# Routed feed-forward behind a graph layer: row buffers held until the tile is sent, and the gate product on VectorE

## The chip, the cores and the metric

One core of a Trainium2 chip runs the whole program. The metric is the device time of one execution in microseconds (us). The kernel before took 460.23 us, the median of three runs (459.99 to 460.5).

## What is computed

A graph attention layer over 4096 nodes is followed by a mixture of 8 experts, of which each node uses the best 2. Cut to what matters:

```
x = x + relu(softmax(where(adj > 0, leaky(left_i + right_j), -inf)) @ layernorm(x))
xt = layernorm(x)                                    # 4096 x 128
w, idx = top2(softmax(xt @ Wr + br)), renormalised
xe = layernorm(xt) * ln_g[e] + ln_b[e]
y[e] = gelu(xe @ W1[e] + b1[e]) @ W2[e] + b2[e]      # 128 -> 512 -> 128
x = x + sum over the 2 chosen experts of w * y[e]
```

## The kernel before, in words

**Graph part.** The nodes are worked in 8 groups of 512. After each group comes its "post" work: sum, relu, two layer norms, router logits, top 2, rank within the expert, slot. GpSimd then scatters, with indirect DMAs, each token's row twice into `routed_rows` in DRAM, in regions by expert (`scatter`, L503, two DMAs for each of a group's 4 row blocks). A payload row has 130 words: 128 values, the destination row of the result (column D) and the gate (column D+1).

**Expert part.** 39 tiles of 256 routed rows (`NT`), run by `steps` on each engine: tiles 0 to 15 written out, a loop of 8 tiles per turn, and the rest written out. Tiles 0 to 15 hold rows of the first 7 groups alone; the last group's post work is done between the first tiles ("between" lists of each engine). For tile t, with q = t mod 8:

- SyncE, `rows_in` (L390): reads the tile's place from a table, loads 256 rows into `xs[q % 4]`. From tile 4 on it first waits for `row_info` of tile t-4. Its queue also writes padding rows: `pads` (L373), 3 regions ahead of the load of tile 12, 3 ahead of 13 and 2 ahead of 14, from the time `pads_known` is set; ahead of tile 16 it waits until pads, table and all scatters are done.
- TensorE, in step t: `rows_T` of tile t+2 (two transposes, L1334), `up` of t+1 (12 matmuls, L1348), `down` of t (16 matmuls, L1387). `rows_T` waits for the load, and for `x_low` of the tile ahead of it. It is the first work of a step, so what stands behind it on TensorE waits with it.
- ScalarE, in step t: `gelu` of t (L751), `turn_out` of t+2 (L739, L742), `gate` of t-1 (L758, two instructions, one for each 128 rows). Ahead of step 6 it has `post_exp` of the last group, with a table load each way.
- VectorE, in step t: `info` of t (L1166, L1167: copies destination and gate of the tile out of `xs`, after waiting for `sent[q]` of tile t-8), `out_y` of t-1 (L1175), `fetch_w1` and `low_part` of t+2 (L1151, L1152, L1158). The last group's post work stands between these; the slots and the copied tokens (L922 to L966) ahead of step 7.
- GpSimd, `send` (L579): waits for `y_gated`, runs a one-element instruction (`carry_wait`, L494), then two indirect DMAs into `results` (L583), each adding 16 to `sent[q]`. Ahead of tile 4's send stands `last_rows` (`ROWS_AT = 4`): it waits for the last group's slots and tokens and issues that group's 8 scatters (L505).

At the end SyncE loads the results in pieces, VectorE adds the two results and x (L1217, L1222), SyncE stores. The first piece's adds stand ahead of VectorE's steps 37 and 38, the others behind the last `out_y`.

Of the kernel before, what the change touches and what calls it, by code (L numbers as in the profile page):

```python
# [21 lines left out]
U32 = mybir.dt.uint32  # L22
# [7 lines left out]
P = 128  # L30
N = 4096
# [34 lines left out]
LAST = (NT - 1) // UNROLL  # L66
XS = 4
PADS = E * REGION
# [34 lines left out]
def build(nc, x, adj, context, W_common, w_left, b_left, w_right, b_right,  # L103
          Wr, br, ln_g, ln_b, W1, b1, W2, b2, out):
    ctx = ExitStack()
    with ctx:
        def sb(name, shape, dt=FP32):
            return ctx.enter_context(nc.sbuf_tensor(name, shape, dt))

        def sem(name):  # L110
            return ctx.enter_context(nc.semaphore(name))
# [67 lines left out]
        hold = sb("hold", [P, 1])  # L179
        dest = sb("dest", [P, T, 2])  # L180
        pay = sb("payload", [P, IT, 2, PW])
# [14 lines left out]
        pad_at = sb("pad_rows", [P, E], I32)  # L196
        dq = sb("tile_dest", [P, UNROLL, 2], U32)
        gq = sb("tile_gate", [P, UNROLL, 2])
        yo = sb("y_out", [P, UNROLL, 2, D])
# [56 lines left out]
        h_ps, h_gelu, spares_set, spares_out = sem("h_ps"), sem("h_gelu"), sem("spares_set"), sem("spares_out")  # L256
        y_ps, y_added, y_gated, row_info = sem("y_ps"), sem("y_added"), sem("y_gated"), sem("row_info")
        sent = [sem(f"result_sent{k}") for k in range(UNROLL)]
# [37 lines left out]
        def shifted(h, q, d):  # L296

            return h + (q + d) // UNROLL, (q + d) % UNROLL

        def exists(h, q):  # L300

            return not (isinstance(h, int) and not 0 <= UNROLL * h + q < NT)
# [4 lines left out]
        def _(sp):  # L307
# [82 lines left out]
            def rows_in(h, q):  # L390
                if not (isinstance(h, int) and UNROLL * h + q < XS):
                    sp.wait_ge(row_info, UNROLL * h + (q + 1 - XS))
                at = sp.value_load(table[0:1, 1, bass.ds(UNROLL * h + q, 1)], min_val=0, max_val=PADS + (SPARE - 1) * TR)
                sp.dma_start(xs[:, q % XS], routed_rows[bass.ds(at, TR)].rearrange("(a p) w -> p a w", p=P)).then_inc(xs_ld[q % XS], 16)
# [30 lines left out]
        def _(pool):  # L425
# [14 lines left out]
            for t, pattern, base, mult in ((iota8[:], [[1, E]], 0, 0), (region0[:], [[REGION, E]], 0, 0), (carry[:], [[REGION, E]], 0, 0),  # L440
# [12 lines left out]

            nc.gpsimd.iota(padt[:, :, D], pattern=[[P, 2 * E]], base=2 * N + TR * E, channel_multiplier=1,
                           allow_small_or_imprecise_dtypes=True).then_inc(spares_set, 1)
# [57 lines left out]
            def destinations(g, done=None):  # L513
                own(nc.gpsimd.tensor_copy(pay[:, :, :, D], dest[:, bass.ds(IT * g, IT)]))
                pool.wait_ge(xn_ready, g + 1)
                pool.wait_ge(slot_ok, g + 1)
                carry_wait(g if done is None else done)

            def post(g):

                if g:
                    scatter(g - 1, 0)
                    scatter(g - 1, 1)
                add_to_x(g)
                if g == 2:
                    pool.wait_ge(spares_out, 16)
                    nc.gpsimd.iota(padt[:, :, D], pattern=[[P, 2 * E]], base=2 * N, channel_multiplier=1,
                                   allow_small_or_imprecise_dtypes=True).then_inc(consts, 1)
                if g:
                    scatter(g - 1, 2)  # L530
                post_moments(g, 0)
                if g:
                    scatter(g - 1, 3)
                    pool.wait_ge(scattered, 16 * 2 * IT * g)
                if g == G - 2:
                    nc.gpsimd.memset(held[:, 5:6], 0.0).then_inc(early_out, 1)
                post_moments(g, 1)
                for e in range(2 * (g - W1_GROUP), 2 * (g - W1_GROUP) + 2):
                    if 0 <= e < E:
                        low_w1(e)  # L540
                destinations(g)
# [37 lines left out]
            def send(h, q):  # L579
                pool.wait_ge(y_gated, UNROLL * h + (q + 1))  # L580
                carry_wait(UNROLL * h + (q + G - (1 if isinstance(h, int) and UNROLL * h + q < ROWS_AT else 0)))
                for a in range(2):
                    pool.indirect_dma_start(out=results, out_offset=bass.IndirectOffsetOnAxis(ap=dq[:, q, a:a + 1], axis=0),  # L583
                                            in_=yo[:, q, a], in_offset=None).then_inc(sent[q], 16)
# [4 lines left out]
        def _(act):  # L589
# [164 lines left out]

            def gate(h, q):
                act.wait_ge(y_added, UNROLL * h + (q + 1))
                for a in range(2):
                    last = nc.scalar.activation(yo[:, q, a], yb[:, q % 2, a], ACT.Copy, scale=gq[:, q, a:a + 1])  # L758
                last.then_inc(y_gated, 1)

            act.wait_ge(table_ok, 1)
# [5 lines left out]
            def step(h, q):  # L767
                gelu(h, q)
                if exists(h, q + 2):
                    turn_out(*shifted(h, q, 2))  # L770
                if exists(h, q - 1):
                    gate(*shifted(h, q, -1))

# [3 lines left out]
            steps(act, step, between)  # L777
            gate((NT - 1) // UNROLL, (NT - 1) % UNROLL)

        @block.vector  # L780
        def _(dve):
# [378 lines left out]

            def info(h, q):

                if not (isinstance(h, int) and h == 0):
                    dve.wait_ge(sent[q], 32 * h)
                dve.wait_ge(xs_ld[q % XS], 16 * (UNROLL // XS) * h + 16 * (q // XS + 1))
                nc.vector.tensor_copy(dq[:, q], xs[:, q % XS, :, D])  # L1166
                nc.vector.tensor_copy(gq[:, q], xs[:, q % XS, :, D + 1]).then_inc(row_info, 1)  # L1167

            def out_y(h, q):

                e = dve.value_load(table[0:1, 0, bass.ds(UNROLL * h + q, 1)], min_val=0, max_val=E - 1)
                dve.wait_ge(y_ps, UNROLL * h + (q + 1))
                if not (isinstance(h, int) and UNROLL * h + q < 2):
                    dve.wait_ge(y_gated, UNROLL * h + (q - 1))
                nc.vector.tensor_tensor(yb[:, q % 2], ps[:, psY[q % 2], 0:2 * D].rearrange("p (a d) -> p a d", a=2),  # L1175
                                        b2_row[:, bass.ds(e * D, D)].unsqueeze(1).broadcast_to([P, 2, D]), ALU.add).then_inc(y_added, 1)

            def first_w1():
# [19 lines left out]
            def step(h, q):  # L1198
                info(h, q)
                if exists(h, q - 1):  # L1200
                    out_y(*shifted(h, q, -1))
                if exists(h, q + 2):
                    e = fetch_w1(*shifted(h, q, 2))
                    low_part(*shifted(h, q, 2), e)

            def serve(*at):
# [17 lines left out]
            steps(dve, step, between)  # L1224
            out_y(LAST, NT - UNROLL * LAST - 1)
            for n in range(1, len(PIECES)):
                add_pair(n)
                add_rows(n)
# [201 lines left out]
```

## Time and profile before

| what | value |
|---|---|
| median of the runs | 460.23 us |
| the profiled execution's own time | 461.11 us |
| its span | 459.3 us |
| TensorE busy | 422.8 us (92%) |
| VectorE busy | 342.8 us (75%) |
| ScalarE busy | 321.0 us (70%) |
| GpSimd busy | 238.8 us (52%) |
| mean granted TensorE clock | 0.984 |

All times of day below are us from the span's start. The profiled execution lies 0.88 us above the median of the runs, and 1.8 us above its own span; that part lies around the span. In the rows, PE is TensorE, PEld its weight loads, DVE VectorE, ACT ScalarE, POOL GpSimd; SPq is SyncE's queue. The expert part begins near 296 us.

### The profile page before, as it was taken

The page shows a single profiled execution, that of the slowest core. Times are in us where ns is not written, and L with a number is a line of the kernel's source. Part 1 is how long each engine was busy: PE and PEld are TensorE (multiplying, and loading weights), DVE is VectorE, ACT ScalarE, POOL GpSimd, SP SyncE. Part 2 cuts the span into 40 slices and gives each one's busy share as a digit, 9 for nine tenths or more (in the row PEclk, how much of TensorE's full clock was granted, in tenths as well). Part 3 has the DMA queues.
Part 4 walks back from the last instruction along what each step waited for, and adds up shares of the span by engine and source line. Part 5 has one row for each costly group of instructions (what it writes and reads, how often), then busy time and mean ns, then how long its engine had stood idle before and what let it go on. Part 6 is the DMA issues. An engine that isn't in the chain of part 4 may idle for free.

```text
span 459.3 us, 11783 instructions
## 1 busy us (share of the span) xinstructions
PE 422.8 (92%) x3672; PEld 418.4 (91%) x3673; DVE 342.8 (75%) x1044; ACT 321.0 (70%) x617; POOL 238.8 (52%) x435
## 2 busy tenths in 40 slices
PE   2979999999999999999999999989898999999940
PEld 1879999999999999989999999989888999999930
DVE  0999989799788787878787898977677455455652
ACT  1259984973884965684875863478988988989830
POOL 4136312264265164464466365377278888766680
PEclk9999999999999999999999999999999999999985
DMA  7999999999897999889897850122154233222836
GB/s 242 402 387 331 343 387 258 360 363 382 283 299 238 287 330 315 325 226 311 271 299 253 289 182 14 48 65 72 42 142 127 90 92 91 81 85 79 292 115 234
DMA packets 62967, 103.69 MB, mean 226 GB/s; under 512 B 6464, under 2 KB 20448, under 8 KB 62912
## 3 DMA queue, kind: packets, MB, share of 16 engines
q1 hardware_dynamic: 57344, 92.94, 62.1%
q0 software_dynamic: 4848, 9.94, 6.0%
q8 instruction: 28, 0.46, 0.4%
q10 hardware_dynamic: 720, 0.13, 0.2%
q14 instruction: 27, 0.22, 0.2%
HBM read 89.51 MB, written 13.48 MB: 224 GB/s over the span
## 4 chain that ended last, share of the span: by engine, by line
PE 71%; DVE 6%; ACT 6%; DMA 5%; issue 4%; POOL 3%; SPq 2%; ACTq 1%; DVEq 1%; POOLq 0%
PE psum L1299 46%; PE psum L1387 9%; PE psum L1348 7%; PE psum L1283 6%; DVE products L830 2%; DMA w_left_right<-in_L_gnn_w_left 2%; DMA routed_rows<-payload,slot 2%; POOL results L583 1%; PE psum L1334 1%; PE psum L1314 1%; DMA adj_ring<-results 1%; ACT hidden_T L751 1%; ACT mask_ring L599 1%; ACT tile_T_high L739 1%; ACT tile_T_high_less_ln_b L742 1%
## 5 line engine op out<-in xcount | busy, mean ns | idle before, releaser
L1299 PE MATMUL psum<-x_norm_aug,p_buf 128*128 128x129 f32 x2048 | 245.8, 277 | 1.3 <-ACT graph_sums L637 1.0
L1299 PEld LDWEIGHTS psum<-x_norm_aug,p_buf 128*128 128x128 f32 x2048 | 237.4, 193 | 1.9 <-DVE p_buf L1101 1.8
L1101 DVE SCALAR_TENSOR_TENSOR p_buf<-beta_row,right_weight,psum 128x512 f32<-128x512 f32 x256 | 186.2, 743 | 23.6 <-PE psum L1299 17.6
L599 ACT ACTIVATE mask_ring<-adj_ring 128x1024 uint8<-128x1024 f32 x126 | 123.9, 1044 | 3.5 <-DMA adj_ring<-in_adj 3.5
L583 POOL DMA_INDIRECT results<-y_out,tile_dest x78 | 79.5, 1019 | 21.1 <-issue 18.1
L1387 PE MATMUL psum<-wide,hidden_T 128*128 x624 | 76.1, 275 | 1.8 <-ACT hidden_T L751 1.7
L1387 PEld LDWEIGHTS psum<-wide,hidden_T 128*128 128x128 f32 x624 | 72.9, 191 | 2.2 <-issue 2.2
L505 POOL DMA_INDIRECT routed_rows<-payload,slot x64 | 63.2, 987 | 19.3 <-issue 19.0
L1348 PE MATMUL psum<-tile_T_high,w_of_tile 128*128 128x256 f32 x312 | 64.7, 290 | 0.0
L751 ACT ACTIVATE hidden_T<-psum,ln_and_b_columns 128x256 f32<-128x256 f32 x156 | 60.5, 467 | 1.5 <-issue 0.9
L1348 PEld LDWEIGHTS psum<-tile_T_high,w_of_tile 128*128 128x128 f32 x312 | 50.5, 188 | 0.0
L649 ACT ACTIVATE y<-x_rows,post_mean_scratch 128x128 f32<-128x128 f32 x28 | 11.5, 482 | 49.3 <-POOL post_mean_scratch L474 49.3
L1348 PE MATMUL psum<-tile_T_low,w_of_tile 128*128 128x256 f32 x156 | 43.6, 279 | 0.0
L494 POOL TENSOR_TENSOR held_pool<-held_pool 128x1 f32<-128x1 f32 x47 | 10.9, 231 | 61.1 <-DVE slot L930 47.4
L1175 DVE TENSOR_TENSOR y_biased<-psum,b_row 128x256 f32<-128x256 f32 x39 | 16.5, 424 | 34.1 <-PE psum L1387 29.5
L1283 PE MATMUL psum<-ident,mask_ring 128*128 128x128 f32 x256 | 39.5, 278 | 1.5 <-ACT mask_ring L599 1.3
L1283 PEld LDWEIGHTS psum<-ident,mask_ring 128*128 128x128 f32 x256 | 30.6, 144 | 2.4 <-ACT mask_ring L599 1.7
L739 ACT ACTIVATE tile_T_high<-psum,ln_and_b_columns 128x256 fp32r<-128x256 f32 x39 | 22.1, 566 | 11.8 <-PE psum L1334 10.5
L1348 PEld LDWEIGHTS psum<-tile_T_low,w_of_tile 128*128 128x128 f32 x156 | 29.5, 189 | 0.0
L758 ACT ACTIVATE y_out<-y_biased,tile_gate 128x128 f32<-128x128 f32 x78 | 26.6, 389 | 3.7 <-DVE y_biased L1175 3.6
L1151 DVE CAST w_of_tile<-w_high 128x512 fp32r x39 | 17.5, 448 | 14.6 <-issue 12.1
L459 POOL TENSOR_TENSOR post_mean_scratch<-post_stats 128x4 f32<-128x4 f32 x14 | 2.8, 199 | 48.5 <-DVE hold L886 31.0
(204 smaller groups left out, 425.0 us busy)
## 6 DMA issues: line engine op xcount, KB each, us to landing
adj_ring<-in_adj SPq DMA_DIRECT2D x64, 1024.0 KB, 9.5
tile_rows<-routed_rows SPq DMA_DIRECT2D x39, 130.0 KB
wide<-in_L_gnn_context SPq DMA_DIRECT2D x8, 512.0 KB, 9.1
x_rows<-in_x SPq DMA_DIRECT2D x4, 512.0 KB, 12.4
wide<-in_L_ffn_W SPq DMA_DIRECT2D x1, 2048.0 KB, 15.2
x_norm_aug<-results SPq DMA_DIRECT2D x4, 512.0 KB, 6.8
left_row<-left_rows SPq DMA_DIRECT2D x7, 256.0 KB, 9.0
results<-y_out,tile_dest POOLq DMA_INDIRECT x78
```

The costliest lines, as they stand in the source:

```text
L505: pool.indirect_dma_start(out=routed_rows, out_offset=bass.IndirectOffsetOnAxis(ap=slot[:, i, k:k + 1], axis=0), in_=pay[:, i, k], in_offs ...
L583: pool.indirect_dma_start(out=results, out_offset=bass.IndirectOffsetOnAxis(ap=dq[:, q, a:a + 1], axis=0), in_=yo[:, q, a], in_offset=None ...
L599: last = nc.scalar.activation(mring[:, n % RING, at], ring[:, n % RING, at], ACT.Sign)
L739: nc.scalar.activation(xT_hi[:, q % 2], ps[:, psX, 0:TR], ACT.Identity, scale=gcol[:, bass.ds(e, 1)], bias=bcol[:, bass.ds(e, 1)]).then_in ...
L751: last = nc.scalar.activation(hT[:, q % 2, j], ps[:, psH + 2 * ((q + 1) % 2) + j // 2, (j % 2) * TR:(j % 2 + 1) * TR], ACT.Gelu, bias=b1c[ ...
L758: last = nc.scalar.activation(yo[:, q, a], yb[:, q % 2, a], ACT.Copy, scale=gq[:, q, a:a + 1])
L1101: nc.vector.scalar_tensor_tensor(pbuf[:, b % DEEP], beta_row[:, g % 2], wv[:, b:b + 1], turned_mask(b), ALU.max, ALU.mult).then_inc(masked, 1)
L1151: nc.vector.tensor_copy(w1e[:, q % 2, 0], w1_hi[:, bass.ds(e * H, H)])
L1283: last = nc.tensor.transpose(ps[:, TURN + n % RING, i * P:(i + 1) * P], mring[:, n % RING, i].bitcast(FP32), ident[:])
L1299: last = nc.tensor.matmul(at, pbuf[:, b % DEEP, i * P:(i + 1) * P], xh[:, b], start=(b == 0 and i % 2 == 0), stop=(b == NB - 1), skip_grou ...
L1348: last = nc.tensor.matmul(at, w1e[:, q % 2, part, j * P:(j + 1) * P], rows[:, q % 2], start=(n == 0), stop=(n == 2))
L1387: last = nc.tensor.matmul(ps[:, psY[q % 2], a * D:(a + 1) * D], hT[:, q % 2, j, a * P:(a + 1) * P], w2[:, bass.ds(e * H + j * D, D)], star ...
```

## The change

`XS` is 8 and each tile keeps its row buffer until its results are sent: `rows_in` waits for `sent[q]` of tile t-8 (from tile 8 on) in place of `row_info` of tile t-4. The copies of `info` are gone. The destinations are written as 32-bit integers from the start, so that `send` can read them in the row buffer. The gate product moves from ScalarE (two instructions with a scale per row) to one VectorE multiplication for the whole tile, behind `low_part` of the step.

```diff
-XS = 4
+XS = 8
-        dest = sb("dest", [P, T, 2])
+        dest = sb("dest", [P, T, 2], I32)
...
             def rows_in(h, q):
                 if not (isinstance(h, int) and UNROLL * h + q < XS):
-                    sp.wait_ge(row_info, UNROLL * h + (q + 1 - XS))
+                    sp.wait_ge(sent[q], 32 * h)
...
-                own(nc.gpsimd.tensor_copy(pay[:, :, :, D], dest[:, bass.ds(IT * g, IT)]))
+                own(nc.gpsimd.tensor_copy(pay[:].bitcast(I32)[:, :, :, D], dest[:, bass.ds(IT * g, IT)]))
...
-                    pool.indirect_dma_start(out=results, out_offset=bass.IndirectOffsetOnAxis(ap=dq[:, q, a:a + 1], axis=0),
+                    pool.indirect_dma_start(out=results, out_offset=bass.IndirectOffsetOnAxis(ap=xs[:, q, a, D:D + 1].bitcast(U32), axis=0),
...
-            def gate(h, q):
-                act.wait_ge(y_added, UNROLL * h + (q + 1))
-                for a in range(2):
-                    last = nc.scalar.activation(yo[:, q, a], yb[:, q % 2, a], ACT.Copy, scale=gq[:, q, a:a + 1])
-                last.then_inc(y_gated, 1)
...
-            def info(h, q):
-
-                if not (isinstance(h, int) and h == 0):
-                    dve.wait_ge(sent[q], 32 * h)
-                dve.wait_ge(xs_ld[q % XS], 16 * (UNROLL // XS) * h + 16 * (q // XS + 1))
-                nc.vector.tensor_copy(dq[:, q], xs[:, q % XS, :, D])
-                nc.vector.tensor_copy(gq[:, q], xs[:, q % XS, :, D + 1]).then_inc(row_info, 1)
...
+            def gate(h, q):
+
+                dve.wait_ge(y_added, UNROLL * h + (q + 1))
+                nc.vector.tensor_tensor(yo[:, q], yb[:, q % 2], xs[:, q, :, D + 1:D + 2].broadcast_to([P, 2, D]), ALU.mult).then_inc(y_gated, 1)
...
             def step(h, q):
-                info(h, q)
                 if exists(h, q - 1):
                     out_y(*shifted(h, q, -1))
                 if exists(h, q + 2):
                     e = fetch_w1(*shifted(h, q, 2))
                     low_part(*shifted(h, q, 2), e)
+                if exists(h, q - 1):
+                    gate(*shifted(h, q, -1))
```

## Rows read from the trace of the kernel before

**Rows 1.** Busy time in two stretches: us, then PE, PEld, DVE, ACT, POOL
```profile
302.37:350.22 47.85, 43.86 (x377) 42.73 (x378) 36.51 (x157) 41.84 (x100) 30.66 (x39) 1.00 0.33 92
350.22:432.25 82.03, 82.03 (x722) 82.03 (x721) 44.25 (x148) 75.06 (x194) 61.34 (x84) 1.00 0.34 100
```

**Rows 2.** Timeline of PE, line 1334: the turns of tiles 12, 13 and 14
```profile
341.77 0.41 PE L1334 MATMUL psum<-ident,tile_rows 128*128 128x128 f32 x2 [0.21 <-DVE tile_T_low L1158]
...
346.66 0.44 PE L1334 MATMUL psum<-ident,tile_rows 128*128 128x128 f32 x2 [1.28 <-DMA tile_rows<-routed_rows]
...
350.22 0.41 PE L1334 MATMUL psum<-ident,tile_rows 128*128 128x128 f32 x2
```

**Rows 3.** Timeline of SP: the loads of tiles 12, 13 and 14 to 19
```profile
338.45 0.40 SPq L394 DMA_DIRECT2D tile_rows<-routed_rows  x1
...
344.25 0.40 SPq L394 DMA_DIRECT2D tile_rows<-routed_rows  x1
...
347.74 13.11 SPq L394 DMA_DIRECT2D tile_rows<-routed_rows  x6
```

**Rows 4.** Timeline of POOL: last scatters (first and last of 8), then tile 4's send
```profile
331.69 0.19 POOL L494 TENSOR_TENSOR held_pool<-held_pool 128x1 f32<-128x1 f32 x1 [7.71 <-DVE payload L966]
332.37 1.00 POOL L505 DMA_INDIRECT routed_rows<-payload,slot  x1 [0.49 <-issue]
...
341.31 0.96 POOL L505 DMA_INDIRECT routed_rows<-payload,slot  x1 [0.30 <-issue]
...
342.85 0.98 POOL L583 DMA_INDIRECT results<-y_out,tile_dest  x1 [0.16 <-POOL held_pool L494]
344.14 0.97 POOL L583 DMA_INDIRECT results<-y_out,tile_dest  x1 [0.30 <-issue]
```

**Rows 5.** Timeline of DVE: low part of tile 8, then the tokens' copy
```profile
329.36 0.48 DVE L1158 SCALAR_TENSOR_TENSOR tile_T_low<-psum,ln_and_b_columns,tile_T_high_less_ln_b 128x256 fp32r<-128x256 f32 x1 [2.23 <-ACT tile_T_high_less_ln_b L742]
...
331.13 0.42 DVE L966 COPY payload<-payload 128x512 f32<-128x512 f32 x1
```

**Rows 6.** Timeline of ACT at tile 6: the gate of tile 4, then post_exp's table
```profile
323.04 0.69 ACT L758 ACTIVATE y_out<-y_biased,tile_gate 128x128 f32<-128x128 f32 x2
323.75 1.28 ACT L668 ACT_TABLE_LOAD   x1
```

**Rows 7.** Groups by line, 302 to 350 us: busy, mean ns, idle before
```profile
L1334 PE MATMUL psum<-ident,tile_rows 128*128 128x128 f32 x24 | 4.8, 283 | 3.4 <-DVE tile_T_low L1158 2.1 <-DMA tile_rows<-routed_rows 1.3
...
L1175 DVE TENSOR_TENSOR y_biased<-psum,b_row 128x256 f32<-128x256 f32 x11 | 4.6, 423 | 4.1 <-issue 4.0
```

**Rows 8.** Timeline of DVE at the tail: adds with both inputs in SBUF
```profile
434.59 1.21 DVE L1217 TENSOR_TENSOR x_norm_aug<-x_norm_aug 128x1024 f32<-128x1024 f32 x1
...
452.50 0.69 DVE L1217 TENSOR_TENSOR adj_ring<-adj_ring 128x512 f32<-128x512 f32 x1 [5.92 <-DMA adj_ring<-results]
```

**Rows 9.** The chain that ended last, its end: the last send's landing
```profile
446.48 2.24 DMA results<-y_out,tile_dest
```

**Rows 10.** The chain that ended last, 330 to 352 us: start, us, what
```profile
337.62 0.40 SPq L393
...
344.25 2.37 DMA tile_rows<-routed_rows
```

**Rows 11.** Timeline of POOL at the tail: sends of tiles 35 and 38 begin
```profile
434.72 1.14 POOL L494 TENSOR_TENSOR held_pool<-held_pool 128x1 f32<-128x1 f32 x1 [0.82 <-ACT y_out L758]
...
443.79 0.44 POOL L494 TENSOR_TENSOR held_pool<-held_pool 128x1 f32<-128x1 f32 x1
```

**Rows 12.** Timeline of PE: the first sums of the graph, and the last matmuls
```profile
28.43 5.49 PE L1299 MATMUL psum<-x_norm_aug,p_buf 128*128 128x129 f32 x32
...
437.08 4.14 PE L1387 MATMUL psum<-wide,hidden_T 128*128 x32
```

**Rows 13.** Busy time by single us; the seventh number is the granted clock
```profile
445.00:446.00 1.00, 0.00 (x0) 0.00 (x0) 0.96 (x2) 0.00 (x0) 1.00 (x1) 0.54 0.00 0
```

**Rows 14.** The chain that ended last, a stretch late in the graph part
```profile
269.98 3.58 PE psum L1299 x32
```

More of the change, by code:

```diff
@@ L196, in build @@
         pad_at = sb("pad_rows", [P, E], I32)
-        dq = sb("tile_dest", [P, UNROLL, 2], U32)
-        gq = sb("tile_gate", [P, UNROLL, 2])
         yo = sb("y_out", [P, UNROLL, 2, D])
@@ L256, in build @@
         h_ps, h_gelu, spares_set, spares_out = sem("h_ps"), sem("h_gelu"), sem("spares_set"), sem("spares_out")
-        y_ps, y_added, y_gated, row_info = sem("y_ps"), sem("y_added"), sem("y_gated"), sem("row_info")
+        y_ps, y_added, y_gated = sem("y_ps"), sem("y_added"), sem("y_gated")
         sent = [sem(f"result_sent{k}") for k in range(UNROLL)]
@@ L451, in _ @@
                                     pattern=[[1, LATE], [-1, LATE]], channel_multiplier=0).then_inc(consts, 1)
-            nc.gpsimd.iota(padt[:, :, D], pattern=[[P, 2 * E]], base=2 * N + TR * E, channel_multiplier=1,
+            nc.gpsimd.iota(padt[:].bitcast(I32)[:, :, D], pattern=[[P, 2 * E]], base=2 * N + TR * E, channel_multiplier=1,
                            allow_small_or_imprecise_dtypes=True).then_inc(spares_set, 1)
@@ L526, in post @@
                     pool.wait_ge(spares_out, 16)
-                    nc.gpsimd.iota(padt[:, :, D], pattern=[[P, 2 * E]], base=2 * N, channel_multiplier=1,
+                    nc.gpsimd.iota(padt[:].bitcast(I32)[:, :, D], pattern=[[P, 2 * E]], base=2 * N, channel_multiplier=1,
                                    allow_small_or_imprecise_dtypes=True).then_inc(consts, 1)
@@ L770, in step @@
                     turn_out(*shifted(h, q, 2))
-                if exists(h, q - 1):
-                    gate(*shifted(h, q, -1))
             between = {4: (lambda: post_T(G - 1),),
@@ L777, in _ @@
             steps(act, step, between)
-            gate((NT - 1) // UNROLL, (NT - 1) % UNROLL)
         @block.vector
@@ L1225, in _ @@
             out_y(LAST, NT - UNROLL * LAST - 1)
+            gate(LAST, NT - UNROLL * LAST - 1)
             for n in range(1, len(PIECES)):
```

## The prediction

> **What bounds the kernel now.** I first took the busy times of two stretches of the expert part. From tile 14's turn to tile 38's TensorE is busy all of 82.03 us, while ScalarE has 75.06 and VectorE 44.25 [rows 1]: 24 tiles at 3.42 us each, set by TensorE alone. There, taking work from ScalarE gains nothing. In the 47.85 us before, TensorE lacks 47.85 - 43.86 = 3.99 us; that is where the order of the other engines matters. Next I followed who ends the waits there, tile by tile. Tile 12 is turned at 341.77, tile 13 at 346.66 after a wait of 1.28 us for its load, tile 14 at 350.22 [rows 2]. The loads of tiles 12, 13 and 14 are issued at 338.45, 344.25 and 347.74, the padding writes standing between them in SyncE's queue [rows 3]; each lands in time or nearly so. So before asking what the gate product costs, I ask when the new condition of a load, `sent` of tile t-8, is met. For tile 12 that is tile 4's send, and GpSimd has the last group's eight scatters ahead of it.
>
> **The new wait on tile 12.** GpSimd goes on at 331.69, when the last group's tokens are copied; its eight scatters run from 332.37 to past 341.31, and tile 4's two result DMAs start at 342.85 and 344.14 [rows 4]. In the kernel before nobody needed tile 4's send before VectorE's copies of tile 12, some 6 us later. Now SyncE waits for it ahead of the load of tile 12. Step by step:
> - Start of the scatters. The tokens' copy at 331.13 follows tile 8's low part at 329.36, which had waited 2.23 us for ScalarE [rows 5]; ScalarE had been late through the two table loads, the first at 323.75 right behind tile 4's gate at 323.04 [rows 6]. Without the gate that chain moves 323.75 - 323.04 = 0.71 us forward. VectorE's gate of tile 5 now stands between low part and post work: 256 columns from SBUF. The nearest row, 256 columns with one input in PSUM, takes 423 ns [rows 7], and 512 columns of an SBUF product or sum 0.69 us [rows 8]; I take 0.42, bounds 0 and 0.69. Net -0.29. The removed copies of tiles 0 to 6 I credit with nothing. Their bound is the 2.1 us that the turns waited for the low part in this stretch [rows 7], so the start lies between -2.8 and 0.
> - Tile 4's second result DMA: 344.14 - 0.29 = 343.85. Its landing isn't shown there; the last one of the kernel takes 2.24 us from its start [rows 9]. The bounds are 0.97, its issue alone [rows 4], and twice the 2.24. Landed at 346.09.
> - SyncE then reads the tile's place: 338.45 - 337.62 = 0.83 us [rows 3, 10]. Load of tile 12 issued at 346.92.
> - From issue to TensorE's turn 346.66 - 344.25 = 2.41 us, of which 2.37 is the transfer [rows 2, 3, 10]. Tile 12 is turned at 349.33, not 341.77: TensorE stands still for 7.6 us, with the up part of tile 11 and the down part of tile 10 behind the turn though both are ready.
> - Queued behind the waiting load on SyncE: three padding writes and tile 13's load, then two and tile 14's. The spacings stay, 5.80 and 3.49 us [rows 3]: tile 13's load at 352.72, seen at 355.13, while TensorE would come at 349.33 + 3.56 (the spacing of its next two turns [rows 2]) = 352.89, so 2.24 more are lost. Tile 14's load at 356.21, seen at 358.62; TensorE comes at 358.69. Against 350.22 that is **+8.47 us**.
> - Behind it: tile 16's load needs the table (VectorE, behind tile 13's low part) and `sent` of tile 8, four sends of about 2.65 us after tile 4's, so near 356.7. It is needed about 3.2 us ahead of 365.5, so both hide. In the steady part five steps (17.1 us) lie between tile t-8's end and tile t's turn; out_y and gate (some 2.3), a send of 2.65 with its 2.24, and 3.24 of SyncE need 10.5. No wait is left.
>
> **The gate and the copies in the steady part.** VectorE gains 0.42 us and loses two short copies per tile on 44.25 / 24 = 1.84 us of work; ScalarE falls from 3.13. TensorE's 3.42 covers both, so zero. Were that cover gone, the gate would cost 24 x 0.42 = 10 us. The loads of tiles 4 to 7 no longer wait, and 8 to 11 wait for sends issued long before their turns: zero.
>
> **The tail.** After tile 35 GpSimd is the one that is behind: it starts that send at 434.72, and the last at 443.79, back to back [rows 11]. VectorE's gate of tile 35 comes behind the last low part, where the first big add now starts at 434.59 [rows 8]; it ends at 435.01, and GpSimd, which began at 434.72 on ScalarE's gate, begins some 0.1 us behind that. The sends and the adds shift with it, **+0.4 us** (bounds 0, and 0.42 more if the gate also holds up a send).
>
> Sum: 8.47 + 0.4 = 8.9 us. The profiled execution took 461.11, so 470.0 on its own scale; it lies 0.88 above the median, and on the median's scale the forecast is 460.23 + 8.9 = **469.1 us**, 1.9% slower.
>
> **Two effects that the sum holds at nothing.** The clock: TensorE's last matmul ends at 441.22 [rows 12], and the granted clock goes from 1.00 to 0.50 (2.4 to 1.2 GHz) just after 445 [rows 13], some 3.9 us later. A halt of 7.6 us is longer, so tile 12 would be turned at the low level. Early in the kernel 32 matmuls of the graph's sum take 5.49 us [rows 12] against 3.58 late in the graph part [rows 14]: 1.91 us for coming back. That moves TensorE's arrival at tile 13 from 352.89 to 354.80, still ahead of its load at 355.13, so it hides. By the Trainium skill, TensorE: Matmul & The Clock Gate, "What's actually happening", the slow clock is the default and only activity releases it; the rise early and the fall at the end agree with that. By this rule any second halt pays again, the sum with it would be 10.8.
> The other: GpSimd's one-element instruction at 434.72 took 1.14 us against 0.19 [rows 4, 11], under an add of 1.21 us with both inputs in SBUF [rows 8]. The gate is such an instruction and the old one on ScalarE wasn't; three gates (tiles 7 to 9) fall beside the scatters, at most 3 x 0.42 = 1.3 us on the path. The scatters kept their pace beside VectorE's other work, so I add none. The Trainium skill, SBUF — State Buffer, "Who interferes with whom", says that a VectorE instruction with two SBUF inputs contends with a GpSimd instruction that reads SBUF; by it alone the sum would be up to 10.2.
>
> **The rivals.**
> - Slower by more (0.2): the clock stays low over tile 13's wait, or gates catch scatters: 1.3 to 1.9 us more, **470.7 us**. For it speak [rows 11, 13]; against it that the wait for tile 13's load hides one return of the clock.
> - Slower by less (0.15): tile 4's send lands about 1.3 us after its start, and the removed copies bring the scatters 1 us forward: **467.0**. PE's wait for the low part [rows 7] speaks for it, the 2.24 against.
> - Faster (0.03): tile 4's send is in time. It decides at tile 12: a landing by 341.77 - 2.41 - 0.83 = 338.5 us would cost nothing. Then ScalarE's relief shows: 0.71 us at the table switch and the part of the 2.1 us of waits for the low part, say 0.8, less 0.4 at the tail: **459.1**. Against it: the scatters alone run past that time [rows 4].
> - No change (0.02): the compared waits hide each other some other way, or the load isn't held by the send: **460.2**.
>
> **How the numbers follow.** The forecast has 0.6. The range takes in both slower rivals with their bounds: 466.0 (a short landing and an earlier start, with the tail at zero) to 472.0 (a late landing, or clock and port together); outside are the last two cases and the far ends. A measurement of this kernel can tell about 0.2% from no change, and by that bound faster is 0.03, same 0.02, slower 0.95.
>
> **What would show each step.** The profile after should have: the load of tile 12 issued at about 347 and waited for by SyncE on the results' DMA; a halt of TensorE of about 7.6 us ahead of tile 12's turn, then about 2 us ahead of tile 13's, and a granted clock of 0.50 for a few us there; 24 tiles at 3.42 us after it; ScalarE with about 27 us less, VectorE with some 39 x 0.42 less the copies more; the last sends begun about 9 us later than before. Tile 12 turned before 343 would make the prediction wrong in its main step; a steady tile above 3.42 would make the zero for the gate wrong.

## The result and the profile after

The changed kernel takes 471.52 us, the median of four runs (469.56 to 471.86), against 460.37 of the kernel before beside it: ratio 1.0233, 95% interval 1.0203 to 1.0263, so 2.3% slower. The forecast was 469.1 with 466.0 to 472.0.

Part of the 11.15 us between the medians can't be put down to the change. In the profiled executions tile 0 is turned at 298.24 us, against 296.77 before; up to there the change touches only the number type of a few small GpSimd writes, and in the kernels below the same turn comes anywhere from 295.83 to 299.60. I therefore compare the profiles from tile 0's turn on. All turns are starts of the first transpose in TensorE's timeline.

| from tile 0's turn, us | before | after | difference |
|---|---|---|---|
| tile 11 turned | 41.18 | 40.87 | -0.31 |
| tile 12 turned | 45.00 | 52.67 | +7.67 |
| tile 13 turned | 49.89 | 58.38 | +8.49 |
| tile 14 turned | 53.45 | 61.87 | +8.42 |
| tile 38 turned | 135.48 | 144.13 | +8.65 |
| end of the span | 162.53 | 171.66 | +9.13 |

**The halt.** TensorE's timeline of the changed kernel, its transposes of tiles 11 to 14 (answering [rows 2]):

```profile
339.11 0.41 PE L1322 MATMUL psum<-ident,tile_rows 128*128 128x128 f32 x2 [0.26 <-DVE tile_T_low L1147]
...
350.91 0.69 PE L1322 MATMUL psum<-ident,tile_rows 128*128 128x128 f32 x2 [8.19 <-DMA tile_rows<-routed_rows]
...
356.62 0.44 PE L1322 MATMUL psum<-ident,tile_rows 128*128 128x128 f32 x2 [0.47 <-DMA tile_rows<-routed_rows]
...
360.11 0.38 PE L1322 MATMUL psum<-ident,tile_rows 128*128 128x128 f32 x2
```

Tile 12 waits 8.19 us for its rows, tile 13 0.47; in all 39 tiles TensorE waits for rows at these two alone. Why they are late stands in the chain that ended last (start, us, what), read from the bottom up:

```profile
332.45 0.19 DVE payload L955
...
333.45 1.01 POOL routed_rows L503
...
342.47 1.09 POOL routed_rows L503
...
344.10 1.23 POOL results L581
345.63 2.24 DMA results<-y_out,tile_rows
...
348.60 0.40 SPq L392
...
353.55 3.03 DMA tile_rows<-routed_rows
356.62 0.44 PE psum L1322 x2
```

This is the prediction's path in its order: tokens copied, eight scatters (first and last shown), tile 4's two sends, the landing 2.24 us after the second began, SyncE's load of tile 12 at 348.60, and behind it, past three padding writes, the load of tile 13. SyncE's own waits name the same thing: where before its loads waited for VectorE's copies, now the first row is

```profile
SPq L391 <- DMA results<-y_out,tile_rows: 81.9, 26, 21.3
```

Most of these 81.9 us cost nothing, since SyncE is early; TensorE pays for tile 12's.

**The clock.** Single us around the halt; the numbers behind the window are its length, PE, PEld, DVE, ACT and POOL busy, then the granted clock:

```profile
346.00:347.00 1.00, 0.00 (x0) 0.00 (x0) 0.45 (x2) 0.00 (x0) 0.82 (x3) 1.00 0.05 16
347.00:348.00 1.00, 0.00 (x0) 0.00 (x0) 0.00 (x0) 0.00 (x0) 0.97 (x1) 0.82 0.19 66
348.00:349.00 1.00, 0.00 (x0) 0.00 (x0) 0.00 (x0) 0.00 (x0) 0.72 (x1) 0.50 0.19 66
...
353.00:354.00 1.00, 1.00 (x7) 1.00 (x7) 0.85 (x3) 0.01 (x1) 0.70 (x2) 0.50 0.60 182
354.00:355.00 1.00, 1.00 (x9) 1.00 (x9) 1.00 (x3) 0.63 (x2) 0.82 (x3) 0.77 0.34 50
```

TensorE has stood still since 350.91 - 8.19 = 342.72. The clock leaves 1.00 (2.4 GHz) for 0.50 (1.2 GHz) in the us from 347, and is back in the us from 354, with work again from 350.91. The work of that step ends at 356.62 - 0.47 = 356.15, 5.24 us after its start instead of 3.43: the low level costs 1.81 us. With 3.43 us TensorE would have been back at 354.34 and would have waited for tile 13's load until 356.62 all the same, so the 1.81 us are hidden.

**The late tiles** are TensorE's alone, as before [rows 1], but a little longer, 82.25 us against 82.03:

```profile
303.84:360.11 56.27, 45.67 (x378) 44.53 (x379) 38.71 (x145) 35.32 (x79) 38.06 (x49) 0.94 0.27 78
360.11:442.36 82.25, 82.25 (x722) 82.25 (x721) 47.46 (x120) 63.21 (x145) 53.17 (x73) 1.00 0.33 95
```

ScalarE falls from 75.06 to 63.21 and VectorE rises from 44.25 to 47.46. Neither moves TensorE's 3.43 us per tile.

### The profile page after: what moved, and what is told of

Same layout as the page of the kernel before. It is cut to its first block, busy times and chain, and to the rows that moved or that the text cites. A ratio compares the mean times of both kernels' runs of the same rounds, so it can differ in the third digit from the quotient of the medians.

```text
span 469.9 us, 11617 instructions
## 1 busy us (share of the span) xinstructions
PE 422.5 (90%) x3672; PEld 418.2 (89%) x3673; DVE 351.5 (75%) x1005; ACT 300.2 (64%) x539; POOL 238.4 (51%) x435
## 4 chain that ended last, share of the span: by engine, by line
PE 73%; DMA 7%; POOL 5%; DVE 5%; issue 4%; ACT 3%; SPq 2%; DVEq 0%; POOLq 0%; ACTq 0%
PE psum L1287 45%; PE psum L1375 11%; PE psum L1336 8%; PE psum L1271 5%; DMA wide<-in_L_gnn_context 2%; POOL routed_rows L503 2%; POOL results L581 2%; DMA routed_rows<-payload,slot 2%; PE psum L1322 1%; PE psum L1302 1%; ACT mask_ring L597 1%; DMA adj_ring<-results 1%; DVE products L819 1%; DMA results<-y_out,tile_rows 1%; PE psum L1296 1%
## 5 line engine op out<-in xcount | busy, mean ns | idle before, releaser
L581 POOL DMA_INDIRECT results<-y_out,tile_rows x78 | 79.5, 1019 | 23.5 <-issue 20.5
L1336 PE MATMUL psum<-tile_T_high,w_of_tile 128*128 128x256 f32 x312 | 66.3, 296 | 0.0
L1336 PEld LDWEIGHTS psum<-tile_T_high,w_of_tile 128*128 128x128 f32 x312 | 51.7, 192 | 0.0
L1147 DVE SCALAR_TENSOR_TENSOR tile_T_low<-psum,ln_and_b_columns,tile_T_high_less_ln_b 128x256 fp32r<-128x256 f32 x39 | 18.7, 478 | 11.2 <-ACT tile_T_high_less_ln_b L740 10.4
```

The costliest lines, as they stand in the source:

```text
L1147: nc.vector.scalar_tensor_tensor(xT_lo[:, q % 2], ps[:, psX, 0:TR], gcol[:, bass.ds(e, 1)], xT_less_b[:], ALU.mult, ALU.subtract).then_inc ...
L1336: last = nc.tensor.matmul(at, w1e[:, q % 2, part, j * P:(j + 1) * P], rows[:, q % 2], start=(n == 0), stop=(n == 2))
```

## The experiments

All kernels ran on the chip with the kernel before beside them, whose median was 461.4 to 462.0 in these sets. A ratio is to that kernel, with its 95% interval behind it. Differences of 1 us and more between executions lie mostly ahead of tile 0's turn, so I read each profile from that turn on:

| kernel | scatters start | tile 12 | tile 13 | tile 14 | next 24 tiles | tile 0 to end | whole, us |
|---|---|---|---|---|---|---|---|
| before | 34.92 | 45.00 | 49.89 | 53.45 | 82.03 | 162.53 | 460.37 |
| after | 34.53 | 52.67 | 58.38 | 61.87 | 82.26 | 171.66 | 471.52 |
| gate back on ScalarE | 35.24 | 53.36 | 59.62 | 63.05 | 82.27 | 172.06 | 470.91 |
| only the gate moved | 34.51 | 45.15 | 50.02 | 53.93 | 82.35 | 163.42 | 462.58 |
| two sends first | 35.65 | 44.67 | 50.59 | 54.07 | 82.29 | 163.92 | 463.27 |
| padding first | 34.53 | 52.98 | 58.82 | 62.25 | 82.24 | 171.50 | 471.69 |
| clock kept, 70 | 34.54 | 59.97 | 63.41 | 67.37 | 82.47 | 177.12 | 477.10 (three runs) |
| clock kept, padding first, 70 | 34.54 | 59.97 | 63.39 | 67.31 | 82.50 | 176.62 | 476.44 |
| clock kept, 35 | 34.53 | 52.75 | 58.01 | 62.95 | 82.30 | 172.68 | 471.76 (one run) |
| clock kept, padding first, 35 | 34.55 | 52.74 | 56.24 | 60.28 | 82.58 | 169.73 | 468.11 (one run) |
| eight buffers, copies kept | 34.90 | 45.01 | 49.75 | 53.54 | 82.27 | 162.25 | 462.08 |
| neighbours moved | 34.89 | 45.02 | 49.60 | 53.51 | 82.27 | 162.17 | 459.75 (one run) |
| sends and scatters mixed | 35.64 | 44.77 | 48.49 | 53.76 | 82.77 | 163.20 | 462.81 |
| eight buffers, padding later | 34.87 | 44.95 | 49.04 | 53.64 | 82.27 | 162.62 | 461.84 |

"Scatters start" is the start of the one-element instruction ahead of the last group's scatters; the 24 tiles are those from tile 14's turn to tile 38's.

**Gate back on ScalarE, new wait kept.**

```diff
-            def gate(h, q):
-                dve.wait_ge(y_added, UNROLL * h + (q + 1))
-                nc.vector.tensor_tensor(yo[:, q], yb[:, q % 2], xs[:, q, :, D + 1:D + 2].broadcast_to([P, 2, D]), ALU.mult).then_inc(y_gated, 1)
...
+            def gate(h, q):
+                act.wait_ge(y_added, UNROLL * h + (q + 1))
+                for a in range(2):
+                    last = nc.scalar.activation(yo[:, q, a], yb[:, q % 2, a], ACT.Copy, scale=xs[:, q, a, D + 1:D + 2])
+                last.then_inc(y_gated, 1)
```

> The changed kernel with its eight buffers and the new wait, but the gate product back on ScalarE in two instructions, reading the gates in the row buffer; the copies stay out. Theory (the wait for tile 4's send is the whole loss): still about 9 to 10 us slower than before, 469.5 to 471.5 us, TensorE idle for about 8 us ahead of tile 12, and the last group's scatters begin about 0.3 us later than in the changed kernel. Rival (the gate on VectorE is the loss, by its time or its port): back within 1 us of before, below 461.5.

Ratio 1.0195 (1.0146 to 1.0244). The halt stands: tile 12 is turned at 53.36, 0.69 us later than in the changed kernel, and the gate's engine has nothing to do with the wait.

```profile
350.40 0.69 PE L1323 MATMUL psum<-ident,tile_rows 128*128 128x128 f32 x2 [7.52 <-DMA tile_rows<-routed_rows]
```

The scatters start 0.71 us later than in the changed kernel (expected 0.3), and also 0.32 later than in the kernel before, though both have the gate on ScalarE. So the rest of the change, the copies taken out and the new wait, isn't worth nothing there: tile 4's gate and the table load behind it come 0.32 us later with it. Which part of it does this wasn't tried.

That TensorE's wait is 7.52 us and not 8.19 has another cause. In this profile TensorE was itself late, at tile 9 already (35.20 us behind tile 0's turn, against 32.71 in the changed kernel and 33.40 before), because the granted clock fell once more, behind a wait of only 1.79 us:

```profile
328.88 3.56 PE L1376 MATMUL psum<-wide,hidden_T 128*128 x16 [1.79 <-ACT hidden_T L749]
...
330.00:331.00 1.00, 1.00 (x7) 1.00 (x7) 0.93 (x6) 1.00 (x4) 0.00 (x0) 0.50 0.06 16
```

The kernel before had a wait of 1.66 us at the same place and kept 1.00. Behind the long halt the clock stayed low for 10.2 us here, and tile 13 came 6.26 us after tile 12 without waiting for its load: 2.83 us more than 3.43, all of it the clock's.

**Only the gate moved**, to the kernel before with its four buffers and copies.

```diff
+                nc.vector.tensor_tensor(yo[:, q], yb[:, q % 2], gq[:, q].unsqueeze(2).broadcast_to([P, 2, D]), ALU.mult).then_inc(y_gated, 1)
```

> The kernel before with four buffers, the copies and its old wait, but the gate product on VectorE in one instruction, behind the low part. Theory: no more than 0.5 us from before either way (0.4 us later at the tail, 0.3 us earlier at the last group's scatters, tile 13's load moves with them), 460.0 to 460.8 us, no halt ahead of tile 12, 24 tiles at 3.42 us. Rival (the gate on VectorE costs in every tile or blocks GpSimd): over 462.

Ratio 1.0024 (1.0001 to 1.0047): slower by about as much as can be told at all, and from tile 0's turn 0.89 us longer, where 0.5 had been expected at most; the median of 462.58 even lies where the rival had it. But the loss isn't in the steady tiles: from tile 16 on this kernel has 3.42 us for each. By the turns 0.64 of it is lost at tiles 14 and 15, where VectorE builds the last tiles' table (a reduction of 1.76 us in one step) and now has the gate ahead of it. Two lines of VectorE's timeline there:

```profile
346.28 0.41 DVE L1172 TENSOR_TENSOR y_out<-y_biased,tile_gate 128x256 f32<-128x256 f32 x1
346.61 1.76 DVE L1033 TENSOR_REDUCE tile_table<-tile_past_expert 128x23 f32<-128x368 f32 x2
```

Tiles 14 and 15 are turned 3.91 and 3.74 us after the tile ahead of each (before: 3.56 and 3.45). In the changed kernel these two come after 3.49 and 3.43 us: the halt gives VectorE that time, and the cost doesn't show.

**Two sends ahead of the scatters.**

```diff
-            ROWS_AT = 4
+            ROWS_AT = 6
```

> The changed kernel with one number changed: the last group's eight scatters stand ahead of tile 6's send, not of tile 4's. Theory (tile 12's load waits for tile 4's send, which stands behind the scatters): loads of tiles 12 and 13 are as early as before, the halt of 8.2 us goes, tile 14's load waits for tile 6's send that lands near 347 and so costs at most 1 to 2 us; 460.0 to 462.5 us. Rival (the loss comes from something else in the eight buffers, as the reading of destinations in the rows): stays above 468.

This is the test of the cause, in one number: the eight buffers, the new wait and the gate stay, and 7.7 of the 9.1 us go. Ratio 1.0029 (1.0005 to 1.0054). Tile 12 is turned at 44.67. The median, 463.27, lies 0.8 above the range that I gave. Most of the rest is tile 13, 5.92 us behind tile 12 against 4.89 before, and not as the theory had it: SyncE doesn't wait for a send ahead of its load, the load only takes long to land, issued behind three padding writes and ahead of two more. From the chain of this kernel:

```profile
344.02 4.21 DMA tile_rows<-routed_rows
```

The same load took 2.37 us before [rows 10] and 3.03 in the changed kernel; what slows it wasn't tried.

**All padding ahead of tile 12's load.**

```diff
-            steps(sp, rows_in, {12: (lambda: pads(0, 3),), 13: (lambda: pads(3, 6),), 14: (lambda: pads(6, E),),
+            steps(sp, rows_in, {12: (lambda: pads(0, E),),
```

> The changed kernel with all eight padding writes ahead of tile 12's load, where SyncE waits for tile 4's send anyway. Tile 12 keeps its halt. In the changed kernel tile 13 was turned 5.71 us behind tile 12, with a wait of 0.47 us for its load. Theory (that wait is all that the queue behind the halt still costs, as the low clock fills the rest): 0.5 us less than the changed kernel, near 470.9. Rival (the padding writes behind the waiting load cost the 2.24 us that the prediction's step gave them, whatever the clock does): 2 us less or more, below 469.5.

Ratio 1.0206 (1.0157 to 1.0255). No wait for tile 13's load is left, and yet tile 13 follows tile 12 by 5.84 us (5.71 in the changed kernel):

```profile
352.58 0.69 PE L1322 MATMUL psum<-ident,tile_rows 128*128 128x128 f32 x2 [8.49 <-DMA tile_rows<-routed_rows]
...
358.42 0.38 PE L1322 MATMUL psum<-ident,tile_rows 128*128 128x128 f32 x2
```

Not even the 0.5 us came. The granted clock was low for 10.2 us here instead of 6.8, and filled what the load no longer took. As nothing waits for a load, 5.84 - 3.43 = 2.41 us are the clock's alone: its price grows with the time that it stays low, 1.81 us in the changed kernel, 2.41 here and 2.83 with the gate back on ScalarE.

**The clock kept up.** Idle matmuls ahead of tile 12's turn, into a PSUM bank that nobody reads at that time.

```diff
+            def fill():
+                for k in range(70):
+                    nc.tensor.matmul(ps[:, Y_T, 0:P], ident[:], ident[:], start=True, stop=True)
...
-            between = {3: (lambda: post_T(G - 1),), 4: (lambda: post_logits(G - 1),), 6: (lambda: post_ranks(G - 1),),
+            between = {3: (lambda: post_T(G - 1),), 4: (lambda: post_logits(G - 1),), 6: (lambda: post_ranks(G - 1),), 10: (fill,),
```

> The changed kernel with 70 idle matmuls of 128 columns on TensorE ahead of tile 12's turn, into a bank that nobody reads, so that TensorE works through its halt and the clock should stay at 1.00; they end before tile 12's rows come. Told as the time from tile 12's turn to tile 13's, 5.71 us in the changed kernel: theory (tile 13's load, queued behind padding writes, is there at 5.0 us whatever the clock does): 5.0 to 5.2, so 0.5 to 0.7 us won in all. Rival (the low clock costs by itself): back to 3.6, 2 us won.

I had mis-sized it: each of the 70 runs as two, 140 in the records, and they took 15.80 us, twice the halt:

```profile
341.82 15.80 PE L1386 MATMUL psum<-ident 128*128 128x128 f32 x140
357.45 0.38 PE L1322 MATMUL psum<-ident,tile_rows 128*128 128x128 f32 x2
```

One of the four executions took 2539.03 us, for which no trace shows a reason; the other three took 476.39 to 477.41. The kernel is 3.4% slower than before, and as every load had landed by then, its 3.44 us from tile 12 to 13 tell nothing of the loads. The kernel with the padding in front as well has the same fault (3.42 us, ratio 1.0326):

> The changed kernel with both: the 70 idle matmuls that keep the clock up in the halt, and all padding writes ahead of tile 12's load. Theory (the low clock and the queue of SyncE behind the halt are two costs of about 2 us that lie beside each other, so either alone gives back little): tile 13 follows tile 12 by 3.5 to 3.6 us, 2.1 us less than the changed kernel. Rival (a third thing holds tile 13): stays over 5.0.

Both were repeated with `range(35)`. The first, padding where the change has it:

> As the run that keeps the clock up, with half as many idle matmuls (35, each of which runs as two, 70 in the records), some 7.9 us by the 0.113 us apiece of that run, so that they end ahead of tile 12's rows. Theory (tile 13's load, queued behind padding writes, is there about 5.0 us behind tile 12's turn whatever the clock does): tile 13 follows tile 12 by 5.0 to 5.2 us instead of 5.71. Rival (the low clock costs by itself): 3.6.

The matmuls end before tile 12's rows come, and the granted clock stays at 1.00 through the stretch:

```profile
341.65 7.98 PE L1386 MATMUL psum<-ident 128*128 128x128 f32 x70
349.00:350.00 1.00, 0.63 (x6) 0.44 (x4) 0.00 (x0) 0.00 (x0) 0.71 (x1) 1.00 0.58 180
...
350.07 0.44 PE L1322 MATMUL psum<-ident,tile_rows 128*128 128x128 f32 x2 [0.44 <-DMA tile_rows<-routed_rows]
...
355.33 0.44 PE L1322 MATMUL psum<-ident,tile_rows 128*128 128x128 f32 x2 [1.61 <-DMA tile_rows<-routed_rows]
...
360.27 0.44 PE L1322 MATMUL psum<-ident,tile_rows 128*128 128x128 f32 x2 [1.30 <-DMA tile_rows<-routed_rows]
```

Tile 13 follows by 5.26 us (5.0 to 5.2 expected), now with 1.61 us of open waiting for its load instead of 0.47. The 0.45 us less than 5.71 are mostly the load's own: issued at 352.62, it had TensorE go on 2.71 us later, against 356.62 - 353.55 = 3.07 in the changed kernel. Even this isn't won in the end: tile 14's load took 4.12 us to land in this run, and TensorE waited 1.30 for it, so the whole is 1.0 us longer than the changed kernel's.

With the padding in front too:

> As the run before it, and all padding writes ahead of tile 12's load. Theory (the low clock and SyncE's queue are two costs of about 2 us that lie beside each other; the padding writes alone taken away left 5.84 us from tile 12's turn to tile 13's): 3.4 to 3.7 us, and from tile 0's turn to the end about 2 us less than the changed kernel's 171.7. Rival (a third thing holds tile 13): over 5.0.

```profile
349.31 0.44 PE L1322 MATMUL psum<-ident,tile_rows 128*128 128x128 f32 x2 [0.42 <-DMA tile_rows<-routed_rows]
...
352.81 0.38 PE L1322 MATMUL psum<-ident,tile_rows 128*128 128x128 f32 x2
...
356.85 0.41 PE L1322 MATMUL psum<-ident,tile_rows 128*128 128x128 f32 x2 [0.44 <-DVE tile_T_low L1147]
```

Tile 13 follows by 3.50 us, and tile 0 to the end takes 169.73, 1.93 less than the changed kernel. Padding away alone: nothing. Clock up alone: nothing in the whole, and 0.45 us at tile 13. Both: 2 us. That is what two costs of about 2 us look like when they lie beside each other. The whole times of these two are single runs; the reading rests on the turns.

**Eight buffers with the copies kept, and neighbours moved.** Two kernels on where the 0.01 us per tile come from, by which the late tiles of every kernel with eight buffers are longer than before. The first is the kernel before with `XS = 8`; the second keeps four buffers and only moves what lies behind them:

```diff
         xs = sb("tile_rows", [P, XS, 2, PW])
+        sb("gap", [P, 4 * 2 * PW])
         yb = sb("y_biased", [P, 2, 2, D])
```

> The kernel before with one number changed: eight row buffers, the copies kept, a load waiting for the copies of tile t-8. The gate stays on ScalarE. Theory: within 0.5 us of before from tile 0's turn to the end (162.5 us there), tile 13 still waiting for its load behind the padding writes, no halt at tile 12. If the 3.43 us per tile of the changed kernel and of the gate on ScalarE with it (3.42 before and with the gate alone moved) comes from the eight buffers' place in memory, the 24 late tiles take 82.25 here; if it comes from loads that wait for sends or destinations read in the rows, 82.03.

> The kernel before with an unused gap behind its four row buffers, so that the tiles behind them (the turned rows that TensorE's up part reads among them) lie where the eight buffers put them; nothing else differs. Theory (the 0.01 us more per tile in every kernel with eight buffers comes from the place of those tiles): the 24 late tiles take 82.25 us, not 82.03. Rival (it comes from the row buffers or their loads): 82.03.

Both take 82.27 us for the 24 tiles. So neither the new wait nor the destinations read in the rows nor the gate lengthens a steady tile; the place of the tiles behind the buffers does. In the chain it shows in the 12 matmuls that read the turned rows. Neighbours moved:

```profile
387.44 1.43 PE psum L1349 x12
390.87 1.42 PE psum L1349 x12
```

Only the gate moved, with the tiles in their old place:

```profile
386.41 1.41 PE psum L1347 x12
389.83 1.41 PE psum L1347 x12
```

The first of the two is also the answer to whether more row buffers help by themselves: ratio 1.0015 (0.9994 to 1.0036), no.

**Two tries at a version that beats both.** The first keeps the change and orders GpSimd's work by who needs it first (`ROWS_AT = 6`, the fourth row block scattered ahead of tile 8's send) and the padding writes ahead of tiles 14 and 15. The second keeps the copies and the gate on ScalarE, with eight buffers, and moves the padding alone:

```diff
-            steps(sp, rows_in, {12: (lambda: pads(0, 3),), 13: (lambda: pads(3, 6),), 14: (lambda: pads(6, E),),
+            steps(sp, rows_in, {14: (lambda: pads(0, 4),), 15: (lambda: pads(4, E),),
```

> The changed kernel with its waits met in time: tiles 4 and 5 are sent ahead of the last group's scatters, three of its four row blocks are scattered ahead of tile 6's send and the fourth ahead of tile 8's; the padding writes stand behind tile 13's load, four ahead of tile 14's and four ahead of tile 15's. Theory: no halt at tile 12 and no wait at 13; tile 14's load waits for tile 6's send, landing near 344; from tile 0's turn to the end 161 to 162.5 us, so 0 to 1.5 us faster than before. Rival (GpSimd has too much to do between 331 and 351 us, a load of 14 to 17 waits for a send): 163 to 165.

> Eight row buffers with the copies kept and the gate on ScalarE, as in the earlier run of these, and the padding writes behind tile 13's load, four ahead of tile 14's and four ahead of tile 15's. Theory (the only wait for a load that is left there is tile 13's, for padding writes ahead of it in SyncE's queue): that wait of 1.1 to 1.3 us goes and no other comes; from tile 0's turn to the end 160.9 to 161.5 us against 162.5 before, so some 0.2% faster. Rival (the wait moves to tile 14 or 15): 162 to 163.

The first is slower than before, 1.0026 (1.0012 to 1.004), the second the same, 0.9991 (0.9964 to 1.0017); both expectations missed. The wait for tile 13's load did go in both. In the second:

```profile
346.62 0.41 PE L1334 MATMUL psum<-ident,tile_rows 128*128 128x128 f32 x2 [0.48 <-DVE tile_T_low L1158]
351.22 0.41 PE L1334 MATMUL psum<-ident,tile_rows 128*128 128x128 f32 x2 [0.97 <-DVE tile_T_low L1158]
```

VectorE's low part ends the waits in its place, 0.48 and 0.97 us, as its table work falls into these steps. In the first it is 1.65 us at tile 14. In the second tile 14 is turned 8.69 us behind tile 12, against 8.45 before, so taking away the 1.28 us of tile 13's load [rows 2] gained nothing: VectorE was nearly as late.

## Why the prediction was right, and where it wasn't

- **The wait moved onto tile 12's load: right**, in place, cause and size. `ROWS_AT = 6` alone takes the halt away, and the gate's engine doesn't matter to it.
- **Start of the scatters:** forecast -0.29, measured -0.39, and in part by luck. With the gate back on ScalarE they start at +0.32, where the prediction credited the removed copies with nothing; moving the gate brings 0.71 with eight buffers and 0.41 with four.
- **From there to tile 4's second send: missed.** Forecast unchanged, 344.14 - 331.69 = 12.45 us [rows 4]; measured 345.63 - 332.77 = 12.86, so 0.41 us more. GpSimd's start in the changed kernel:

```profile
332.77 0.19 POOL L492 TENSOR_TENSOR held_pool<-held_pool 128x1 f32<-128x1 f32 x1 [6.85 <-DVE payload L955]
```

- **Landing of tile 4's send:** forecast 2.24, measured 2.24. **SyncE's reading:** forecast 0.83, measured 348.60 - 345.63 - 2.24 = 0.73. **From issue to turn:** forecast 2.41, measured 350.91 - 348.60 = 2.31. Counted from tile 0's turn, the second send started 0.31 us later than forecast, and these two took 0.2 of it back: tile 12 +7.56 forecast, +7.67 measured.
- **From tile 12 to 13:** forecast 5.80, measured 5.71, but from two terms that missed and made up for each other. The loads lie 353.55 - 348.60 = 4.95 apart, not 5.80; in the row of before one padding write had been slow. And the load lands after 3.03 us, not 2.37.
- **Up to tile 14:** forecast +8.47, measured +8.42.
- **The clock hidden by the load: right for the changed kernel's profile.** Its price was 1.81 us against 1.91 forecast, and the run with clock and padding both taken out shows that it is hidden, not absent. It isn't hidden by much: TensorE at full clock would have waited 356.62 - 354.34 = 2.28 us for the load, and with the clock low for 10.2 us, as in two of the kernels above, it cost 2.41 and 2.83. The rule that I named from the Trainium skill's TensorE: Matmul & The Clock Gate, "What's actually happening", agrees as far as fall and return go: from 1.00 to 0.50 in the halt without work, and back at 1.00 in the us from 354, with work again from 350.91. The second payment, which would have made 10.8, didn't come in this profile. With the gate back on ScalarE the low clock was paid for twice, once behind a wait of 1.79 us ahead of the long halt. So a halt need not be long for it, and which of the short ones pays isn't known.
- **The gate at nothing in the steady part: right**, by the kernel with the gate alone moved. **The steady tile at 3.42: missed** by 0.01, 0.23 us in all, through the tiles' place in memory, which the prediction didn't look at.
- **The tail:** forecast +0.4, measured +0.48. The first of the sends in arrears starts at 445.22, 2.85 us behind tile 38's turn; before it was 434.72, 2.47 behind [rows 11], so the gate's part is 0.38. VectorE's timeline of the changed kernel there:

```profile
444.72 0.41 DVE L1162 TENSOR_TENSOR y_out<-y_biased,tile_rows 128x256 f32<-128x256 f32 x1
445.05 1.22 DVE L1204 TENSOR_TENSOR x_norm_aug<-x_norm_aug 128x1024 f32<-128x1024 f32 x1
```

And GpSimd's, behind that gate:

```profile
445.22 1.10 POOL L492 TENSOR_TENSOR held_pool<-held_pool 128x1 f32<-128x1 f32 x1 [0.83 <-DVE y_out L1162]
```

The last stretch differs by up to 0.6 us between kernels with the same tail (27.05 before, 26.44 with eight buffers and copies kept), so a single profile doesn't settle 0.1 us of it.
- **The port between VectorE and GpSimd: at nothing, where the path to tile 12 has 0.41 us more.** From the scatters' start to tile 4's second send GpSimd took 12.44 to 12.46 us in four kernels with the copies and the gate on ScalarE, 12.65 with the gate on ScalarE and no copies, 12.86 in the changed kernel and 13.02 with only the gate moved. So about half of the 0.41 goes with the gate on VectorE and the rest with what else changed; that it is the port, and not another effect of VectorE's order, wasn't tried. In the tail the one-element instruction took 1.10 us again under the big add that begins just ahead of it, which agrees with the Trainium skill's SBUF — State Buffer, "Who interferes with whom". The eight scatters took 342.47 - 333.45 = 9.02 us from first to last, against 8.94 before [rows 4]; most of the 0.41 us lies in tile 4's first send, 1.23 us against 0.98.
- **What the engines do less and more:** ScalarE was to have about 27 us less; it has 321.0 - 300.2 = 20.8 us less, as the two instructions of a gate partly overlapped others and didn't take their 0.69 us out of the busy time. Nothing in the sum hangs on it.
- **The time as a whole:** forecast +8.9, measured +9.1 from tile 0's turn. The median is 2.4 us above the forecast. Of that 0.2 is in the table, 1.47 us lie ahead of tile 0's turn, where executions differ, and 0.7 come from the scale: the profiled execution of before lay 0.88 us above its median, that of the changed kernel 0.17. No step of the prediction allowed for the last two, so it is luck that the range held the time: it was wide for other reasons.

## What to carry to other kernels

When a buffer is kept until its last reader has finished, the wait for it moves to that reader's queue: look there for what else stands ahead, for the one tile where a long block of other work comes in between, not at the average. Then ask who stands behind the new wait in its own queue. And a wait that ends last may cover another that is nearly as late: here neither row loads in time nor a kept clock made the kernel shorter until both were there, and a removed wait for a load uncovered VectorE.

## What the runs showed of the hardware that I hadn't expected

- Moving tiles by 4160 bytes per partition lengthens 12 matmuls that read some of them by about 0.01 us, 3.42 to 3.43 us per tile, in every kernel with the tiles moved. What in the address does it wasn't tried.
- A load of 130 KB issued among padding writes took 2.37, 3.03, 4.12 and 4.21 us to land in four kernels; the median over all 39 loads of the changed kernel is 2.2.
- After TensorE's last work the clock fell 3.9 us later in the kernel before, and in the halt some 4.9 us after it. With the gate back on ScalarE it fell behind a wait of 1.79 us, with TensorE at work again; 1.66 us at the same place in the kernel before left it at 1.00.
- A result DMA of GpSimd that began within a big add of VectorE took 1.79 us instead of 0.97 to 0.98, once in each of the two profiles (at 444.39 before, at 455.00 after).
- Tile 0's turn, at the end of the same graph part, lay between 295.83 and 299.60 us. Its spread is as large as most effects above; I didn't look for its cause.
